# Warming products, the place of one bias line's product, and the order of two transfers in an attention and experts kernel

## The diff under test

The bias line's load stands behind the first tile and the first two weights. There are 11 warming products instead of 10, and 2 more behind the first transposes; the first queries come before the seeds; the bias line's product comes behind the second tile's keys, in work bank 2 instead of 0, and its copy on ScalarE behind the first queries' and ahead of the second keys'. The load of Bo and the spread of the fourth tile's block A keys are issued ahead of the experts' second half.

```diff
--- before.py
+++ after.py
@@ -56,7 +56,7 @@
 
 
 WORK_USES = (
-    ("rows", 0, 0), ("A_x_t", 0, 2), ("A_k", 0, 1), ("A_q", 0, 3), ("A_k", 1, 0),
+    ("A_x_t", 0, 2), ("A_k", 0, 1), ("A_q", 0, 3), ("A_k", 1, 0), ("rows", 0, 2),
     ("A_x_t", 1, 2), ("A_k", 2, 1), ("A_v", 0, 0), ("A_q", 1, 2), ("A_v", 1, 3),
     ("A_k", 3, 0), ("A_pt0", 0, 3), ("A_pt1", 0, 2), ("A_pt2", 0, 1), ("A_x_t", 2, 3),
     ("A_r", 0, 2), ("A_pt3", 0, 1), ("A_att", 0, 2), ("A_q", 2, 3), ("A_o", 0, 0),
@@ -329,10 +329,10 @@
                 sp.wait_ge(sem["out"], t + 1)
                 sp.dma_start(out[t], y_out[t]).then_inc(sem["store"], 16)
 
-            load_line()
             load_x(0)
             load_weight("Ak")
             load_weight("Aq")
+            load_line()
             load_x(1)
             load_ctx(1)
             load_weight("Av")
@@ -354,10 +354,10 @@
             load_rows(1)
             load_weight("Bq")
             load_rows(3)
+            load_weight("Bo")
+            spread_keys("A", 3)
             load_experts(1)
             spread_keys("B", 0)
-            load_weight("Bo")
-            spread_keys("A", 3)
             spread_keys("B", 1)
             spread_keys("B", 2)
             spread_keys("B", 3)
@@ -578,13 +578,14 @@
                 pe.matmul(take_work("bias", t)[:, 0:EMBED], gates_t[t][:], expert_bias[:], start=True, stop=True).then_inc(
                     sem["bias_mm"], 1)
 
-            warm_up(10)
+            warm_up(11)
+            A_x_t(0)
+            warm_up(2)
+            A_k(0)
+            A_q(0)
+            seed("A", 0)
+            A_k(1)
             row_spread(0)
-            A_x_t(0)
-            A_k(0)
-            seed("A", 0)
-            A_q(0)
-            A_k(1)
             scores("A", 0, 0)
             scores("A", 0, 1)
             A_x_t(1)
@@ -866,10 +867,10 @@
             act.dma_start(columns[:], dram["cols"]).then_inc(sem["ld_cols"], 16)
             act.dma_start(mask_u8[:, 0], dram["mask"][:, 0]).then_inc(sem["ld_m0"], 16)
             x_copy(0)
-            row_copy(0)
             first_keys_high(0)
             first_keys_high(1)
             queries("A", 0)
+            row_copy(0)
             keys_high("A", 1)
             tanh_of_gains()
             x_copy(1)
```

## What the kernel has to compute

```python
x = x + tanh(g_xattn) * cross_attention(layernorm(x), ctx, ctx, mask, ...)   # block A, 16 heads of 16
x = x + tanh(g_ffn) * ffn(layernorm(x), ...)

def cross_attention(query, key, value, mask, Wq, bq, Wk, bk, Wv, bv, Wo, bo):
    q, k, v = heads(query @ Wq.T + bq), heads(key @ Wk.T + bk), heads(value @ Wv.T + bv)
    scores = where(mask, -1e9, q @ k.T / sqrt(16))
    return softmax(scores) @ v @ Wo.T + bo

def ffn(x, ...):                       # block B
    a = causal_self_attention(q and k from rope(x), v from x)
    x1 = layer_norm(x + a @ out_proj.T + b) * w1 + b1
    gates = softmax(x1 @ gate_w.T + gate_b)          # the top 2 of 8 are kept
    moe = sum over the chosen experts of gate * (x1 @ expert_w.T + expert_b)
    return layer_norm(x1 + moe) * w2 + b2
```

## The kernel as it stood

| what | us |
|---|---|
| median of 3 runs (lowest, highest) | 120.02 (119.94, 120.23) |
| profiled execution, its own time | 121.03 |
| span of its slowest core (cores 114.6 to 119.2) | 119.2 |
| TensorE, VectorE, ScalarE, GpSimd busy in the span | 107.1, 97.9, 77.8, 71.4 |
| VectorE's first normalised tile: start, length | 5.62, 0.41 |
| TensorE's first transposes: start, length | 7.19, 0.69 |
| ScalarE's copy of the bias line: start, length | 8.19, 0.59 |
| TensorE's products for the third tile's keys: start, length | 14.82, 1.06 |
| VectorE's first two maxima: start, length | 14.93, 1.28 |

### One profiled run, no edit

The page is one execution under the profiler, slowest core; times in us unless marked ns, Lnnn a source line. Parts: engine busy times, 40 slices in busy tenths (PEclk is TensorE's granted clock), DMA queues, the critical chain, the costliest instruction groups (busy, mean ns, idle before and its releaser), DMA issues. The chain is left out here.

```text
span 119.2 us, 3204 instructions; the slowest of 8 cores (114.6 to 119.2 us)
## 1 busy us (share of the span) xinstructions
PE 107.1 (90%) x1082; PEld 83.8 (70%) x1082; DVE 97.9 (82%) x253; ACT 77.8 (65%) x301; POOL 71.4 (60%) x131
## 2 busy tenths in 40 slices
PE   7999998787999779999999999999888999999900
PEld 2357997466669467797888888778666877887800
DVE  4337599597977889889799889889999989999892
ACT  2122489979999949999999999989922300113200
POOL 5444038939887777889969796879673211101811
PEclk9999999999999999999999999999999999999995
DMA  4899123799900620000200201100000010000111
GB/s 92 138 314 324 38 88 105 208 326 310 381 16 3 176 93 0 5 0 3 93 0 2 86 5 44 52 0 0 3 0 5 0 44 0 0 0 8 44 44 44
DMA packets 5506, 9.23 MB, mean 77 GB/s; under 512 B 985, under 2 KB 2673, under 8 KB 5234
## 3 DMA queue, kind: packets, MB, share of 16 engines
q1 hardware_dynamic: 5058, 8.82, 23.1%
q10 hardware_dynamic: 432, 0.21, 0.8%
HBM read 6.66 MB, written 0.52 MB: 60 GB/s over the span
## 5 line engine op out<-in xcount | busy, mean ns | idle before, releaser
L807 ACT ACTIVATE probs<-bank,neg_max_B 128x128 f32<-128x128 f32 x64 | 20.7, 430 | 1.8 <-DVE neg_max_B L1103 1.8
L807 ACT ACTIVATE probs<-bank,neg_max_A 128x128 f32<-128x128 f32 x64 | 20.6, 439 | 0.2 <-DVE neg_max_A L1103 0.2
L1552 POOL TENSOR_TENSOR inv_sums<-probs 128x256 f32<-128x256 f32 x16 | 12.6, 789 | 9.9 <-ACT probs L807 9.2
L518 PE MATMUL bank<-ident,probs 128*128 128x128 f32 x128 | 18.0, 275 | 0.0
L817 ACT ACTIVATE probs_t<-bank 128x512 f32<-128x512 f32 x24 | 14.9, 692 | 2.2 <-PE bank L518 2.2
L518 PEld LDWEIGHTS bank<-ident,probs 128*128 128x128 f32 x128 | 14.5, 141 | 1.9 <-issue 0.9
L392 PE MATMUL bank<-w_experts_hi,u_hi 128*128 128x512 f32 (+1 forms) x34 | 14.0, 411 | 0.8 <-DVE scratch L1194 0.5
L1194 DVE SCALAR_TENSOR_TENSOR scratch<-bank,gates,scratch 128x256 f32<-128x256 f32 x28 | 13.3, 477 | 0.5
L392 PE MATMUL bank<-w_experts_hi,u_lo 128*128 128x512 f32 (+1 forms) x34 | 13.0, 381 | 0.0
L392 PE MATMUL bank<-w_experts_lo,u_hi 128*128 128x512 f32 (+1 forms) x34 | 12.9, 380 | 0.0
L1103 DVE TENSOR_REDUCE neg_max_B<-bank 128x4 f32<-128x512 f32 x16 | 10.4, 683 | 1.8 <-PE bank L509 1.7
(11 more groups left out here) (142 smaller groups left out, 269.6 us busy)
## 6 DMA issues: line engine op xcount, KB each, us to landing
w_experts_f<-in_experts SPq DMA_DIRECT2D x2, 1024.0 KB, 9.2
k_masked<-scratch SPq DMA_DIRECT2D x14, 128.0 KB, 2.1
rows<-in_line SPq DMA_DIRECT2D x3, 256.0 KB, 7.7
x_in<-in_x SPq DMA_DIRECT2D x4, 128.0 KB, 6.2
out<-x_in SPq DMA_DIRECT2D x4, 128.0 KB, 1.7
ctx_t<-in_ctxT SPq DMA_DIRECT2D x3, 128.0 KB, 6.6
w_Ak<-in_Ak SPq DMA_DIRECT2D x1, 256.0 KB, 5.8
w_Aq<-in_Aq SPq DMA_DIRECT2D x1, 256.0 KB, 6.0
```

Of the source, the lines that this page charges most:

```text
L518: done = pe.transpose(bank[:, i * P:(i + 1) * P], probs[prob_slot(tag, t)][:, b * GROUP + i, :], ident[:])
L807: done = act.activation(probs[prob_slot(tag, t)][:, n, :], score_banks[b][:, i * P:(i + 1) * P], ACT.Exp, bias=neg_max[tag][t][:, n:n + 1] ...
L1552: pool.tensor_tensor(half_sums[t], exps[:, :, 0:P // 2], exps[:, :, P // 2:P], ALU.add).then_inc(sem[tag + "_half"], 1)
```

## Timing with the edit

New time over old: 1.0226, so slower.

The changed kernel takes 122.87 us (median of 4 runs, 122.15 to 123.60) against 120.12 us (4 runs, 119.94 to 120.23): the ratio is 1.0226 with a 95% interval of 1.0145 to 1.0307, so it is slower, by about 2.3%. The profiled execution took 122.15 us.

What follows compares the result with a forecast made beforehand. TensorE was taken as the limit at the start, with ScalarE then working without a long break until 40 us. Sum: 120.02 - 0.5 (earlier first maxima) - 0.2 (wait for a spread) = 119.3 us, range 118.3 to 120.6 us.

Steps and rivals of the forecast that it cites:

- Then the bias line costs about 1.0 us at full speed and its copy 0.59 us, and only behind them ScalarE takes the second keys: Head, before the first maxima: ScalarE takes second keys at 13.3 us instead of 13.74, first maxima start near 14.4, not 14.93.
- If the denser work brings the speed by about 10 us, the queries end near 10.6 us instead of 12.21 and the second keys near 11.7 instead of 13.70: TensorE in the head: full speed, seen only near 13 us before, comes by about 10 us, so queries and second keys end earlier.
- First keys should end near 9.2 us instead of 9.62: TensorE in the head: 2.07 us of bias line goes out; 0.44 us before the transposes and 0.88 us behind them come in.
- Perhaps 0.2 us: Later stages: of TensorE's 1.4 us wait for a spread of keys, 0.2 us goes with output weight and other spread moved.
- The way to slower: Head: speed only at 13.3 us, second keys end 13.2, bias line 14.3, copy 14.9; kernel 121.2 us; chance of slower 0.25.

## Looking back

### Why the prediction was wrong

**The main cause.** The bias line's product and its copy were put between the second tile's keys and ScalarE's copy of those keys. VectorE's own step on the second keys waits for that copy and stands ahead of the first maxima, and the first exponentials wait for the maxima, so both are in the chain to the exponentials, from which on ScalarE works almost without a break. Moved alone in the kernel before, they raise the mean span of the cores from 116.32 to 118.19 us; the time was 120.61 us in one run and 123.26 to 124.38 in the three others, against 120.37. Two kernels that differ only in their place (and the product's work bank), both with the other parts of the change but with the bias line's load first, have mean spans of 118.33 us (product and copy late) and 115.97 (early), or 1.84 us apart when the kernel before measured beside each is taken off. The whole change raised the mean span by 2.05 us, from 116.51 to 118.56 in the profiled executions, and the time by 2.75 us, from 120.12 to 122.87. On a core at full speed the same shows in two pairs of rows. ScalarE on core 0, the kernel before and then the changed one:

```profile
...
10.28 0.63 ACT L789 ACTIVATE scratch<-bank,columns 128x128 fp32r<-128x128 f32 x2 [0.27 <-PE bank L385]
...
12.50 2.18 ACT L807 ACTIVATE probs<-bank,neg_max_A 128x128 f32<-128x128 f32 x8
...
```

```profile
...
11.80 0.60 ACT L844 ACTIVATE rows<-bank 128x512 f32<-128x512 f32 x1 [1.55 <-PE bank L401]
12.29 0.62 ACT L790 ACTIVATE scratch<-bank,columns 128x128 fp32r<-128x128 f32 x2
...
14.19 2.18 ACT L808 ACTIVATE probs<-bank,neg_max_A 128x128 f32<-128x128 f32 x8 [0.82 <-DVE neg_max_A L1104]
```

ScalarE took the second keys at 10.28 us and now takes them at 12.29 us, and the exponentials start at 14.19 us instead of 12.50. In the mean of the cores the way from the second keys' products to their copy grew from 1.28 to 2.76 us.

**"Then the bias line costs about 1.0 us at full speed and its copy 0.59 us, and only behind them ScalarE takes the second keys": right in kind and size.** The two took 1.12 and 0.60 us. What failed is what they were weighed against.

**"If the denser work brings the speed by about 10 us, the queries end near 10.6 us instead of 12.21 and the second keys near 11.7 instead of 13.70": the step that failed.** It was read from core 1 alone, the slowest, which made its first keys at half speed (1.95 us). Five of the eight cores of that same execution made them in 1.06 to 1.13 us and had little to win from an earlier rise, but paid the bias line in full: their first exponentials came 1.5 to 1.8 us later on four of them, and 4.1 us later on the fifth, whose first keys were now made at half speed. And on core 1 the rise did not come sooner: the products of 274 ns start at 13.4 us in both kernels. There the second keys ended at 14.33 us, 2.6 later than forecast. The first keys' end makes 1.6 of that (10.83 instead of 9.2 us), the mask's seeds 0.5, which now stand between the queries and the second keys and which the forecast left out, and the products of queries and second keys 0.5 more. The rows of the other cores were in the trace before.

**"First keys should end near 9.2 us instead of 9.62": wrong, mostly by a transfer that the prediction never looked at.** Its own rows give about 9.3: an input ready at 6.03 us, 0.48 us from the transposes' start to the keys, 0.88 us of warming products, and keys of 1.95 us. They ended at 10.83 us. The 2 KB load that stood first in SyncE's queue also kept the larger ones behind it 0.4 us back. Without it the first keys' weight (256 KB) was issued at 1.23 us instead of 1.62, and so no longer behind the 10 KB of columns, which ScalarE issued at 1.20 us before and at 1.24 now. The issues of the columns on core 1 (KB each, us from issue to landing), the kernel before, the changed one, and the changed one with that load first again:

```profile
...
columns<-in_cols ACTq DMA_DIRECT2D x1, 10.0 KB, 3.2
...
```

```profile
...
columns<-in_cols ACTq DMA_DIRECT2D x1, 10.0 KB, 4.8
...
```

```profile
...
columns<-in_cols ACTq DMA_DIRECT2D x1, 10.0 KB, 2.6
...
```

GpSimd's head mask waits for the columns and stands ahead of the first tile's reciprocal root, so the tile was normalised at 6.55 us in the mean instead of 5.25. The Trainium skill, "DMA: Bandwidth & Descriptors", section "Issuing engines are not separate DMA queues", says that transfers started by different engines run on the same 16 DMA engines and interleave. The trace agrees: the columns, on ScalarE's queue, took 3.6 to 5.1 us to land on the eight cores instead of 2.4 to 3.3, when only the loads on the other queue had moved ahead. With that load first again, and nothing else changed, the tile is normalised at 5.25 us and the first exponentials start 1.1 us earlier, though the distance stays at 2.74 us. So this is a second cause in the head. How much of the time it costs is not settled: the mean span fell by 0.6 us, which is within the noise, as four cores lost the gain in a later stage.

**"Perhaps 0.2 us" less of a wait for a spread of keys, from the two transfers moved: nothing that shows.** With them back in their old places the mean span is 118.83 us instead of 118.92.

**The way to slower was the right one and too mild.** It said: if the speed still comes only at 13.3 us, ScalarE takes the second keys at 14.9 us on core 1 and the kernel takes 121.2 us. The speed came at 13.4 us there, and ScalarE took them at 15.92 us, since the late columns held everything back as well. The next stage, from the first maxima of the first tile to those of the second, also grew, by 0.4 us in the mean but not on core 1 (8.71 us in both kernels). It takes 8.71 us on every core of the changed kernel and of the one with the product and copy alone moved, and 8.15 on every core with them early in the changed kernel; in the kernel before, with them early too, it takes 8.71 and 8.72 us on the two cores that were at half speed until after 13 us. What lengthens it is not shown.

**The two warming products behind the transposes** cost about 0.5 us: without them the first keys and the first exponentials start 0.6 us earlier, and three cores make the first keys at half speed in both. The mean span fell by 0.45 us, which is within the noise.

### What to carry to other kernels

Before a side job is moved out of a stretch that looks full, ask what waits there anyway: in its old place this one lay in the wait for the first tile and a weight (with the load first, the first keys start at 7.23 us with it there and at 7.24 without it), in its new one between a product and the copy that everything waits for. Look at the same stretch on all cores, since the slowest one may be slow for a reason that the others don't have. And a small load in front of large ones is a delay for them that something else, on another queue, may have been living on.

### What the runs showed of the hardware

**TensorE's speed in the first 13 us differs from core to core, and the granted clock shows only a part of it.** In the changed kernel five cores made the first keys in 1.05 us and three, cores 1, 3 and 4, in 1.92, 1.58 and 1.54 us. On cores 3 and 4 TensorE had come to full speed (transposes of 0.44 us), idled 2.18 and 1.93 us for the normalised tile, and the granted clock then reads 0.50 from about 9 to 12 us. Core 3 after, one stretch (us, busy us of PE, PEld, DVE, ACT and POOL, granted clock, DMA share, GB/s):

```profile
...
9.00:10.00 1.00, 1.00 (x7) 1.00 (x6) 0.00 (x0) 0.00 (x0) 0.05 (x1) 0.50 0.97 335
...
```

On core 1 the same products took the same 421 ns each up to 12.5 us, but the granted clock reads 1.00 there throughout. So a reading of 1.00 at the start of this kernel does not show full speed; the durations do. The three cores that idled longest for the tile (1.90 to 2.18 us, the others 0.70 to 1.42) are the slow ones here, but a pause is not the whole story. In the kernel before, cores 1 and 6 made the bias line's product in 2.07 us and the first keys in 1.95 and 1.91 without a pause, so they had not come to full speed yet; core 3 had, idled 0.99 us for a weight, and its clock reads 0.50 from 8 to 11 us; and with the bias line's load first, 11 warming products and the product late, core 3 idled 1.49 us for that weight and made its keys in 1.13 us. In the two kernels with that load first, 11 warming products and 2 behind the transposes, all 16 cores took 1.05 to 1.13 us. The Trainium skill, "TensorE: Matmul & The Clock Gate", Part 1, names the levels 1.2 and 2.4 GHz and says that the number of products at the lower one varies from run to run of one kernel. The traces agree: in three kernels with the same program up to the first keys, three, one and four of eight cores made them at the lower level.

**A spread of keys can stand behind a 1 MB load.** On core 5 of the changed kernel the stage of the third tile took 10.11 us instead of 8.2. The waits from 22 to 34 us there, and the DMA issues (operation, count, KB each, median us to landing) from 22 to 32 us:

```profile
...
PE bank L509 <- DMA k_masked<-scratch: 1.8, 1, 1.8
...
```

```profile
...
k_masked<-scratch SPq DMA_DIRECT2D x4, 128.0 KB, 8.6
...
```

The spreads, in the median of the whole kernel 2.2 us from issue to landing on this core, took 8.6 us there; the experts' first half had been issued 0.5 us ahead of the first of them (21.06 and 21.59 us), which is the likely cause and was not tried. The long landing alone does not make the wait: in the same stretch the spreads took 6.0 to 9.3 us on the seven other cores, and of these only core 1 waited, 0.3 us. Together with stops of TensorE for nothing that the profile shows, up to 2.4 us long in the same stretch, this makes single cores 1 to 4 us later, other ones in each kernel. Since the slowest core sets the time, it can hide a gain: with the bias line's load first the mean span fell from 118.92 to 118.33 us and the time rose from 122.87 to 123.75 us. What decides which core it hits stays open.
